# One-hots made for five windows at a time from two tensors, and a projection in three groups of nodes

**Trace summary.** How to read it: one execution, slowest core, us unless ns; L and a number is a source line. 1 busy time by engine, 2 the same in 40 slices (tenths; PEclk the granted TensorE clock), 3 DMA queues, 4 the chain that set the end, 5 groups by cost and what they waited for, 6 DMA issues and landing times. The chain is left out here.

```text
span 4716.5 us, 86665 instructions
## 1 busy us (share of the span) xinstructions
PE 3592.1 (76%) x22511; PEld 2376.8 (50%) x22512; DVE 2991.8 (63%) x9870; ACT 1545.2 (33%) x4049; POOL 3462.8 (73%) x3374
## 2 busy tenths in 40 slices
PE   5478888749999899999973766676666666766674
PEld 3223333324444545445432666666666666666664
DVE  8999999831131312213133788878888888888887
ACT  0089999830010100001011333333333333333331
POOL 2178888877777777777777777777777777777772
PEclk8899999969999999999986999999999999999998
DMA  9424434589999899999963444444444444444442
GB/s 374 157 87 167 163 144 144 154 229 351 330 306 354 280 353 325 319 353 300 354 224 100 130 132 131 131 132 131 131 132 131 131 131 132 131 131 132 131 131 71
DMA packets 361978, 928.00 MB, mean 197 GB/s; under 512 B 75778, under 2 KB 193486, under 8 KB 360086
## 3 DMA queue, kind: packets, MB, share of 16 engines
q1 hardware_dynamic: 202230, 549.20, 34.2%
q0 software_dynamic: 143248, 319.88, 24.3%
q10 hardware_dynamic: 16400, 57.93, 3.2%
HBM read 726.32 MB, written 200.41 MB: 196 GB/s over the span
## 5 line engine op out<-in xcount | busy, mean ns | idle before, releaser
L940 POOL DMA_INDIRECT records<-recs,pos x1562 | 1733.7, 1110 | 472.8 <-issue 463.0
L1554 POOL DMA_INDIRECT kv<-kv_table,rec x1616 | 1550.6, 960 | 496.6 <-issue 474.9
L1101 PE MATMUL ps<-adj,mh 128*128 128x500 f16 (+1 forms) x6370 | 1313.8, 368 | 16.3 <-DVE ticks L1266 15.1
L1589 PE MATMUL ps<-msg,ohf 128*128 128x136 f32 x3232 | 494.0, 297 | 631.5 <-DVE msg L1652 631.3
L1101 PEld LDWEIGHTS ps<-adj,mh 128*128 128x128 f16 x6370 | 621.2, 98 | 688.1 <-issue 30.0
L1589 PEld LDWEIGHTS ps<-msg,ohf 128*128 128x128 f32 x3232 | 412.1, 194 | 706.6 <-DVE h L1666 352.6
L719 PE MATMUL ps<-h,deg 128*128 128x490 f16 x1875 | 493.0, 372 | 105.4 <-DVE h L621 87.0
L621 DVE TENSOR_SCALAR h<-deg,h 128x490 f16<-128x490 f16 x1875 | 546.4, 345 | 0.0
L1262 DVE TENSOR_TENSOR adj<-adj,quarter 128x128 f16<-128x128 f16 (+25 forms) x305 | 45.7, 208 | 764.2 <-DMA adj<-adj_full 736.4
L1619 ACT ACTIVATE msg<-scores 128x32 f32<-128x32 f32 x404 | 92.6, 229 | 1287.8 <-DVE scores L1647 1287.8
L1578 PE MATMUL ps<-qn,oht 128*128 x3232 | 440.6, 281 | 0.3 <-ACT at L1612 0.2
(11 more groups left out here) (255 smaller groups left out, 4182.4 us busy)
## 6 DMA issues: line engine op xcount, KB each, us to landing
adj<-adj_full SPq DMA_DIRECT2D x420, 875.0 KB, 5.9
adj_full<-blk SPq DMA_DIRECT2D x12, 6125.0 KB
records<-deg ACTq DMA_DIRECT2D x1, 56576.0 KB, 164.2
rec<-records SPq DMA_DIRECT2D x404, 136.0 KB
recs<-in_edge_attr POOLq DMA_DIRECT2D x71, 704.0 KB
kv<-kv_table,rec POOLq DMA_INDIRECT x1616
records<-recs,pos POOLq DMA_INDIRECT x1563
adj<-adj_tail SPq DMA_DIRECT2D x35, 437.5 KB, 3.7
```

Source lines behind the costliest of these rows:

```text
L940: G.indirect_dma_start(out=k.rec_d, out_offset=bass.IndirectOffsetOnAxis(ap=k.pos[:, at:at + 1], axis=0), in_=k.recs[:, q, j, :], in_offse ...
L1101: last = mm(bank, mh[:, part, hi, :], adj[:, c, x * width:(x + 1) * width], start=(hi == 0 and part == 0), stop=True, skip_group_check=True)
L1554: G.indirect_dma_start(out=kv[:, q, j, :], out_offset=None, in_=k.kv_d, in_offset=bass.IndirectOffsetOnAxis(ap=rec[:, q, j, RD:RD + 1].bit ...
L1589: last = mm(PS[:, 6 + q % S, j // 2 * MW:(j // 2 + 1) * MW], ohf[:, q, j, :], msg[:, q, j, :], start=(j % 2 == 0), stop=(j % 2 == 1))
```

**Starting point.**

| what | us |
|---|---|
| median of three runs (lowest, highest) | 4732.04 (4731.92, 4741.76) |
| time of the profiled execution | 4718.21 |
| its span | 4716.5 |
| TensorE busy in the span | 3592.1 |
| VectorE busy | 2991.8 |
| GpSimd busy | 3462.8 |

**Computes.**

```python
# layer 0: five rounds of graph convolution with self loops
deg = segment_sum(ones, dst); norm = deg[src] ** -0.5 * deg[dst] ** -0.5
h = leaky(batchnorm(x @ W1 + b1)); h = h / norm_of(h)
for _ in range(5):
    agg = segment_sum((h @ W)[src] * norm[:, None], dst) + bias
    h = leaky(batchnorm(agg))
x = layernorm(x + h / norm_of(h))
# layer 1: attention over the edges, row = src, col = dst, 8 heads of 16
scores = (Q[row] * (K[col] + edge_attr @ we + be)).sum(-1) / 4
w = softmax of scores over the edges of one row
x = layernorm(x + segment_sum(w * V[col], row) @ wo + bo)
```

**Modification.** The one-hots of five windows are now made by four VectorE comparisons, each of two tensors: the column numbers, and the edges' numbers, which lie twice beside each other in fp16 and are repeated over the columns. ScalarE makes no one-hots any more. Of the ten destinations of a window the first tile of edges covers 0 to 6, the second 1 to 9, the third 5 to 9 (`COVER`), a destination has 50 columns where it had 49, and the preparation checks for each tile whether its edges lie within its cover, and otherwise takes the older general way. In the projection the 13 batches of nodes go in groups of four, five and four, and ScalarE normalises.

```diff
-WC = NB * WD
+HC = NB + 1
+WC = HC * WD
+COVER = ((0, 7), (1, 10), (5, 10))
...
-            def windows(w0, xs):
-                for x in xs:
...
-                    v.wait_ge(done, w + 1)
-                    for c in range(WT):
-                        if c == 0 or x % WPP not in BY_ACT:
-                            V.tensor_scalar(ohl[:, lq, c * P:(c + 1) * P], codes[:, 0:P], k.wlo[:, bass.ds(w * WT + c, 1)], None, ALU.is_equal)
-                    for c in range(WT):
-                        last = V.tensor_scalar(ohc[:, q, c, :], codes[:, :], k.wcode[:, bass.ds(w * WT + c, 1)], None, ALU.is_equal)
-                    last.then_inc(ready, 1)
+            def numbers(n, low, wide):
+                return codes[:, low:low + wide].rearrange("p (o c) -> p o c", o=1).broadcast_to([P, n, wide])
+
+            def spread(of, n, wide):
+                return of.rearrange("p (t x) o -> p t x o", x=1).broadcast_to([P, n, wide // 2, 2])
+
+            def pairwise(of, n):
+                return of.rearrange("p t (x o) -> p t x o", o=2)
+
+            def five(f, q):
+                if type(f) is not int or f > 0:
+                    v.wait_ge(done, f * WPP - WPP + SL)
+                own = bass.ds(f, 1)
+                n = WPP * WT
+                V.tensor_tensor(pairwise(ohl[:, q, :, :], n), pairwise(numbers(n, 0, P), n),
+                                spread(k.wlo[:, own, :, :, :].rearrange("p g j c o -> p (g j c) o"), n, P), ALU.is_equal)
+                for c, (least, end) in enumerate(COVER):
+                    wide = (end - least) * HC
+                    to = ohc[q][:, begin[c]:begin[c] + WPP * wide].rearrange("p (t x) -> p t x", t=WPP)
+                    last = V.tensor_tensor(pairwise(to, WPP), pairwise(numbers(WPP, least * HC, wide), WPP),
+                                           spread(k.wcode[:, own, :, c, :].rearrange("p g j o -> p (g j) o"), WPP, wide), ALU.is_equal)
+                last.then_inc(ready, 1)
...
-                for c in range(WT):
-                    last = nc.tensor.matmul(PS[:, q, 0:WC], ohl[:, lq, c * P:(c + 1) * P], ohc[:, q, c, :], start=(c == 0), stop=(c == WT - 1))
+                for c, (least, end) in enumerate(COVER):
+                    wide = (end - least) * HC
+                    at = begin[c] + x * wide
+                    last = nc.tensor.matmul(PS[:, q, least * HC:end * HC], ohl[:, slot, x * WT + c, :], ohc[slot][:, at:at + wide],
+                                            start=(c == 0), stop=(c == WT - 1), skip_group_check=True)
...
+GROUPS = (range(0, 4), range(4, 9), range(9, 13))
...
+            def normal(g):
+                a, e = span(GROUPS[g])
+                act.wait_ge(root, g + 1)
+                A.activation(mv[:, a:e, 3], mv[:, a:e, 2], ACT.Sqrt).then_inc(rooted, 1)
+                act.wait_ge(scaled, g + 1)
+                for x in range(a, e):
+                    A.activation(x1[:, x, :], x1[:, x, :], ACT.Identity, bias=mv[:, x, 3:4], scale=mv[:, x, 2:3]).then_inc(x1_ready, 1)
...
-            for x in range(NB):
-                V.tensor_scalar(x1[:, x, :], x1[:, x, :], mv[:, x, 0:1], mv[:, x, 2:3], ALU.subtract, ALU.mult).then_inc(x1_ready, 1)
```

More of the change, by code:

```diff
@@ L44 @@
 NWT = NW * WT
-LS = 10
-BY_ACT = (0, 1, 3)
-PAIRS = len(BY_ACT)
+COVER = ((0, 7), (1, 10), (5, 10))
 AT_LO, AT_CODE = 4384, 0
@@ L134, in build @@
         k.thr = k.sb("thr", [P, WPP], FP32)
-        k.wlo, k.wcode = k.deg[:, AT_LO:AT_LO + NWT], k.h[:, AT_CODE:AT_CODE + NWT]
+        k.wlo, k.wcode = (of[:, at:at + NWT].bitcast(FP16).rearrange("p (g j c o) -> p g j c o", j=WPP, c=WT, o=2)
+                          for of, at in ((k.deg, AT_LO), (k.h, AT_CODE)))
         k.iota, k.identb = k.sb("iota_b", [P, P], BF16), k.sb("identb", [P, P], BF16)
@@ L222, in prepare @@
         below = sb("below", [P, WPP], FP32)
-        found = sb("found", [P, 4], FP32)
+        found = sb("found", [P, 12], FP32)
         allones = sb("allones", [P, 32], FP32)
@@ L261, in prepare, with twice @@
         full = E - TE
+        def twice(ps, j):
+            return ps[:, 4 + j % 4, 0:WT * WP].rearrange("p (c g o) -> p c g o", c=WT, o=1).broadcast_to([P, WT, WP, 2])
         with nc.Block() as block:
@@ L432, in _ @@
                 for j in range(WPP):
-                    last = V.tensor_scalar(codef[0:WP, j, :], codef[0:WP, j, :], k.thr[0:WP, j:j + 1], float(NB), ALU.subtract, ALU.mult)
+                    last = V.tensor_scalar(codef[0:WP, j, :], codef[0:WP, j, :], k.thr[0:WP, j:j + 1], float(HC), ALU.subtract, ALU.mult)
                 L(last)
-                for c, least in enumerate((-0.5, WC - 0.5)):
-                    last = V.tensor_scalar(flat(wsrc).bitcast(FP32), flat(codef), least, None, ALU.is_ge, ALU.add, accum_out=found[0:WP, c:c + 1])
-                    L(last)
@@ L438, in _ @@
-                V.tensor_tensor(found[0:WP, 2:3], found[0:WP, 0:1], found[0:WP, 1:2], ALU.subtract).then_inc(found_ready, 1)
+                tiles = lambda t, c: t[0:WP, :, c * P:(c + 1) * P]
+                for c, (least, end) in enumerate(COVER):
+                    for n, d in enumerate((least, end)):
+                        L(V.tensor_scalar(tiles(wsrc, c).bitcast(FP32), tiles(codef, c), d * HC - 0.5, None, ALU.is_ge, ALU.add,
+                                          accum_out=found[0:WP, 2 * c + n:2 * c + n + 1]))
@@ L439, in _ @@
+                ends_of = found[0:WP, 0:2 * WT].rearrange("p (c n) -> p n c", n=2)
+                L(V.tensor_tensor(found[0:WP, 6:6 + WT], ends_of[:, 0, :], ends_of[:, 1, :], ALU.subtract))
+                V.tensor_reduce(found[0:WP, 9:10], found[0:WP, 6:6 + WT], AX.X, ALU.add).then_inc(found_ready, 1)
                 V.tensor_tensor(flat(codef), flat(codef), flat(wdst).bitcast(FP32), ALU.add).then_inc(halves_made, 1)
-                windows = k.wcode.rearrange("p (g j c) -> p j c g", j=WPP, c=WT)
@@ L441, in _ @@
                 for j in range(WPP):
                     v.wait_ge(turned, WPP + j + 1)
-                    V.tensor_copy(windows[:, j, :, :], PS[:, 4 + j % 4, 0:WT * WP].rearrange("p (c g) -> p c g", c=WT)).then_inc(taken, 1)
+                    V.tensor_copy(k.wcode[:, :, j, :, :].rearrange("p g c o -> p c g o"), twice(PS, j)).then_inc(taken, 1)
                 v.wait_ge(found_summed, 1)
-                L(V.tensor_scalar(found[0:1, 3:4], PS[0:1, 3, 0:1], float(E), None, ALU.not_equal))
-                L(V.tensor_copy(k.gb[0:1, LEAD + NPR + 9:LEAD + NPR + 10], found[0:1, 3:4]))
+                L(V.tensor_scalar(found[0:1, 10:11], PS[0:1, 3, 0:1], float(E), None, ALU.not_equal))
@@ L448, in _ @@
+                L(V.tensor_copy(k.gb[0:1, LEAD + NPR + 9:LEAD + NPR + 10], found[0:1, 10:11]))
             @block.scalar
@@ L460, in _ @@
                                          accum_out=at[0:WP, 0, j:j + 1]).then_inc(heads_counted, 1)
-                windows = k.wlo.rearrange("p (g j c) -> p j c g", j=WPP, c=WT)
                 act.wait_ge(ge_summed, 1)
@@ L464, in _ @@
                     act.wait_ge(turned, j + 1)
-                    nc.scalar.activation(windows[:, j, :, :], PS[:, 4 + j % 4, 0:WT * WP].rearrange("p (c g) -> p c g", c=WT),
-                                         ACT.Copy).then_inc(taken, 1)
+                    nc.scalar.activation(k.wlo[:, :, j, :, :].rearrange("p g c o -> p c g o"), twice(PS, j), ACT.Copy).then_inc(taken, 1)
             @block.tensor
@@ L526, in _ @@
                 pe.wait_ge(found_ready, 1)
-                nc.tensor.matmul(PS[0:32, 3, 0:1], allones[0:WP, :], found[0:WP, 2:3], start=True, stop=True).then_inc(found_summed, 1)
+                nc.tensor.matmul(PS[0:32, 3, 0:1], allones[0:WP, :], found[0:WP, 9:10], start=True, stop=True).then_inc(found_summed, 1)
 def adjacency(k):
@@ L535, in adjacency @@
     PUT = 4
-    STEP, TAKEN = 20, 6
+    STEP, TAKEN = 4, 6
     GB = BW // WPP
@@ L551, in adjacency @@
         codes = of("deg", WC // 2).bitcast(FP16)
-        ohl = of("deg", LS * WT * P // 2).bitcast(FP16).rearrange("p (q c) -> p q c", q=LS)
+        wide = [WPP * (end - least) * HC for least, end in COVER]
+        begin = [sum(wide[:c]) for c in range(WT)]
+        ohc = [of(n, sum(wide) // 2).bitcast(FP16) for n in ("h", "deg")]
+        ohl = of("h", 2 * WPP * WT * P // 2).bitcast(FP16).rearrange("p (q t c) -> p q t c", q=2, c=P)
         degs = of("deg", 2 * BD).rearrange("p (q c) -> p q c", q=2)
         degpad = of("deg", NP - N)
-        ohc = of("h", SL * WT * WC // 2).bitcast(FP16).rearrange("p (q j c) -> p q j c", q=SL, j=WT)
-        away = of("h", PAIRS * P).bitcast(FP16).rearrange("p (q j c) -> p q j c", q=PAIRS, j=2)
         same = of("h", 4)
-        wbase = of("h", NW)
-        far = ohc[:, :, 0, :]
-        far_l = ohl[:, 0:4, 0:P]
+        wbase = ohc[1].bitcast(FP32)[:, 0:NW]
+        far = ohc[0][:, 0:4 * WC].rearrange("p (q c) -> p q c", q=4)
+        far_l = ohl[:, 0, 0:4, :]
         onesq = sb("onesq", [P, P], FP16)
@@ L563, in adjacency @@
```

(144 more changed lines are left out.)

**After the run.** Change in run time: -1.1%.

The changed kernel takes 4682.56 us (median of four runs, 4680.74 to 4683.5), the kernel before 4731.98 us (median of four, 4730.9 to 4741.76); the ratio is 0.9891 with a 95% interval of 0.9873 to 0.9908. It is faster, clear of the noise, but by 49 us instead of the 200 us forecast, and outside the range; since 1.1% is under 2%, the change counts as "the same", which the prediction had given a chance of 0.04.

What follows compares the result with a forecast made beforehand. GpSimd's 1,563 scatters were taken to bound the first half; 160 more during the old 683 us, at 1.35 us each, save 215 us. Both chains then end near 2380 us, gathers start about 205 us earlier: 4,530 us, range 4,495 to 4,620.

Steps and rivals of the forecast that it cites:

- That the last scatter sets when the attention's gathers can start, not the build or the projection: End of the first half: the first gather waits for GpSimd's 1,563 record scatters; build, convolution and projection have about 60 us of slack.
- That the two-tensor comparisons take 4.2 us for five windows and the build shrinks by about 150 us: VectorE's graph build: four two-tensor comparisons take some 4.2 us per five windows instead of 5.5, about 150 us less over 125 fives.
- That GpSimd's scatters recover their later rate of 1.35 us during the build, because the slowdown goes with the single-source form of the comparison: GpSimd during the build: scatters go from 2.01 to 1.35 us each, so the old 683 us hold 505 rather than about 345.
- That keys and values are ready near 2370 us, 150 us sooner by the build and 20 us by the regrouped projection: End of the projection: build about 150 us shorter, regrouping perhaps 20 us more, so keys and values are ready near 2370 us.
- That the kernel could come out slower because the repeated operands take twice as long a column, 0.96 ns: Build comparisons: at twice 0.48 ns a column, five windows take 7.5 us and the kernel ends near 4,910 us; slower, chance 0.11.

**Why the prediction was wrong.**

The forecast was 4,530 us, between 4,495 and 4,620; the changed kernel took 4682.56 us, 49 us less than the kernel before. A scatter here is one of GpSimd's 1,563 indirect DMAs that copy edge records, 128 at a time, and the build is the stage in which VectorE makes the one-hots.

*That the last scatter sets when the attention's gathers can start, not the build or the projection:* right. In the changed kernel the first gather starts 5.3 us after the last scatter's issue, while keys and values had been ready for 190 us.

*That the two-tensor comparisons take 4.2 us for five windows and the build shrinks by about 150 us:* right. Four comparisons of 0.80 to 1.32 us, 0.52 ns a column, 4.2 us for five windows, 520 us of VectorE's one-hots instead of 683.

*That GpSimd's scatters recover their later rate of 1.35 us during the build, because the slowdown goes with the single-source form of the comparison:* this step failed, and it alone costs the forecast. A scatter took 2.14 us in the build, where it had taken 2.01. The evidence for the step was never there: the rows of before showed the slow rate beside one form only, and no stretch in which the other form filled VectorE. Whether the old comparisons are what slowed the scatters in the kernel before was not tried either.

The main cause of the measured outcome: a VectorE comparison that reads two tensors from SBUF holds back GpSimd's scatters, which stayed as slow as they had been beside the old comparisons of one tensor, so that VectorE's part of the build became 163 us shorter, but most of what it gained was spent waiting for the scatters: after the projection VectorE, TensorE and ScalarE stand still for 190 us. With half of the columns compared and the column numbers in PSUM the kernel took 4534.61 us, 970 ns a scatter instruction; with the same numbers in SBUF, in instructions of the same form and length, 4693.15 us, 1729 ns. With VectorE kept as busy by sums over one tensor, it took 4531.98 us, 151 us less than the changed kernel and about what had been forecast for it (4,530 us); a scatter then took 1.43 us in the build, still a little more than the 1.35 us reckoned with. What the prediction expected of the scatters thus came true beside these sums and beside comparisons with one input in PSUM, and not beside comparisons with both inputs in SBUF.

What is left of the gain follows from the two rates. Each microsecond that the build is shorter is a microsecond in which a scatter takes 1.35 us instead of 2.01, worth 1 - 1.35/2.01 = 0.33 us: 163 us are worth 54 us. The rate in the build fell from one scatter in 2.01 to one in 2.14 us, which is 15 scatters fewer in 520 us, 20 us at the later rate. That leaves 34 us, and the gathers started 34 us earlier in the profiled executions; so close an agreement is partly chance.

The Trainium skill (SBUF — State Buffer, section "Who interferes with whom") states that a VectorE instruction with two SBUF inputs contends with a GpSimd instruction that reads SBUF and not with one that only writes it. By that rule the scatters, which read row numbers, are held back and the direct DMA is not: the runs agree, 1729 against 970 ns and 1405 against 1406 ns. By this rule the scatters would not recover, and the prediction, which named the same pages for the read side, did not make that a rival. The same section also infers, and says that it infers, that two-tensor operations do not stall a DMA of GpSimd because making descriptors needs the write side; for an indirect DMA the measurement differs.

*That keys and values are ready near 2370 us, 150 us sooner by the build and 20 us by the regrouped projection:* they were ready at 2362.84 us, 170 us sooner, but partly by luck. The build ended 157 us sooner (ScalarE's last block at 773.3 instead of 930.0 us), the convolution took 18 us less, which the forecast did not have and whose cause was not looked for, and the projection took 4 us more, 82.3 instead of 77.9 us. With the old projection put back it took 82.8 us. Since the scatters end later, none of this changes the time.

*That the kernel could come out slower because the repeated operands take twice as long a column, 0.96 ns:* it did not happen; 0.52 ns a column is close to the 0.48 ns worked out from the older two-tensor rows.

Not tried: whether the kernel before would lose its slow scatters too if its comparisons took their input from PSUM. Why its scatters are slow, and why its rate and that of the changed kernel come so close, 2.01 and 2.14 us, through different forms of comparison, stays open.

**What to carry to other kernels.**

While GpSimd makes indirect DMAs beside a busy VectorE, count how many inputs each VectorE instruction reads from SBUF: two held the scatters back here. One alone is no safe sign, since the old comparisons of one tensor went with slow scatters too (2.01 us each). An input from PSUM freed the scatters, but at a price: with fp32 numbers in PSUM half of the columns took as long as all of them had in fp16 (1150 and 1154 ns), so the full one-hots would take about twice as long, by an estimate from these two figures, and a gain is not shown. Before a stage is shortened, look for what else passes through it: here a stage 163 us shorter was worth 34 us, since the scatters advance through the same time, at two thirds of their later speed. A rate that is bad beside one form of instruction is no evidence that it will be good beside another; for that a stretch with the other form is needed.

**What the runs showed of the hardware.**

An indirect DMA of GpSimd took 970 ns beside two-tensor operations with one input in PSUM and 1729 ns beside the same with both inputs in SBUF; a GpSimd copy of 128x44 int32 took 237 and 734 ns. A direct DMA of GpSimd took 1406 and 1405 ns beside them, but 1920 ns beside the comparisons of one fp16 tensor of the kernel before. The kernel before also varied more, for a reason that was not looked for: 4713.0 to 4740.42 us over seven runs, against 4680.74 to 4683.5 us over four of the changed kernel.
